# Windowed attention on eight cores: x stacked on the rows, slices of q and k in pairs, transposes by sets, and a loop of products at the start

## The chip, the cores and the metric

One Trainium2 chip, all 8 cores, no traffic between them. Each core has TensorE (PE; PEld is its weight load), VectorE (DVE), ScalarE (ACT), GpSimd (POOL) and SyncE (SP, which issues DMAs). The metric is the device time in microseconds (us) of the slowest core; each kernel was run three times.

## The reference

x is (4, 192, 192, 64). It is normalised by groups of two channels over the whole image, rolled by (-4, -4), cut into windows of 64 consecutive tokens, and put through attention with 8 heads of 64 and a learned table `pos_emb`; the result is added to x.

```python
q = x_inp @ Wq                                  # 64 -> 512, x_inp is (nw, 64, 64)
kv = x_inp @ Wkv                                # 64 -> 1024
k, v = jnp.split(kv, 2, axis=-1)
q = q.reshape(nw, HEADS, L, DH) * SCALE         # a reshape, not a split by channel
...
sim = jnp.einsum('bhid,bhjd->bhij', q, k) + pos_emb
attn = jax.nn.softmax(sim, axis=-1)
out = jnp.einsum('bhij,bhjd->bhid', attn, v)
out = out.reshape(nw, L, HEADS * DH)
out = out @ Wo + bo
...
x = x + _L0_conv_ref(_gn(x), ...)
```

## The kernel before, in words

A core has half an image: two sets of windows, one in partitions 0 to 63, the other in 64 to 127 (`SETS`). A **slot** is 2 x 2 windows (two sets, two windows `w`); a **step** is three slots (`TILES`), a pair of steps shares its q and k. There are 24 steps and 72 slots, and one more turn of the step loop that finishes the last.

At first all of x (own half and other half) is loaded in 18 pieces of 512 KB for the statistics (`bn_stats`, L567), two tiny products sum them over the groups (L705, L708), and six idle products follow (`keep_clock`, L702). The weights and x are split in a high and a low f16 part (`w_qkv[:, 0]`, `w_qkv[:, 1]`; `x_hl[:, ., 0]`, `x_hl[:, ., 1]`), so that a projection is x_hi w_hi + x_lo w_hi + x_hi w_lo. A step of x is normalised on DVE (L591), rounded to its high part on ACT (L435), and its low part is made on POOL (L374).

Per step TensorE does, each into a pair of PSUM banks:
- three tiles of v, 6 products each (64 rows x 128 columns of the array, 512 columns streamed; `project_v`, L719)
- eight slices of q or k, 12 products each (64 x 64 quarters of the array, four of them at once, 384 columns streamed; `project_qk`, L730)
- three `scores` (L765) and three `weigh` (L798): 32 fp32 products of 64 x 64 each, which the trace shows as x64
- three `transposes` of a slot's probabilities (L779): 8 fp32 products over the whole array, 128 columns streamed
- one `output` (L815): 32 fp32 products, shown as x64, 192 columns streamed.

The ring has four pairs of banks (`PAIRS`), used in the order of a table that `ring_uses` writes out by hand; TensorE waits (`wait_banks`) until the use four before has been read out. ACT reads out all v, all q and one k in four, and the transposed probabilities and the outputs; it also does the exponentials. DVE reads out the other k, adds positions (L621), takes maxima (L630) and sums (L642), inverts them, and finishes a step (`finish`, L661). POOL subtracts maxima (L346), halves the terms of one window's sum (L356), and makes probabilities (L365). Every engine's order in a step is written out by hand at the end of its block. SP loads x by pairs of steps, turns v through DMAs (`turn_v`, L301), stores y and loads the residual.

## Time and profile before

| | us |
|---|---|
| median of 3 runs (lowest, highest) | 535.75 (532.38, 551.34) |
| the profiled execution, device time | 533.21 |
| its span on the slowest core (6); the fastest core (4) | 531.4; 522.8 |
| PE, ACT, DVE, POOL busy on core 6 | 457.6; 406.3; 386.5; 364.5 |

The profile is that of core 6. Its busy shares by fortieths of the span show TensorE nearly idle for the first three (the loading of x for the statistics), then at eight to nine tenths or more until the last one. The chain that ended last is 79% TensorE, spread over all its six kinds of work. Steps begin where `output` of the step before ends; 21 such starts from 91.31 to 481.34 us give 20 whole steps. A matmul's busy time is modelled and overlaps the next one's, so the time that a group of products takes is read from its start to the start of the next group.

### The profile page before, as it was taken

The page shows a single profiled execution, that of the slowest core. Times are in us where ns is not written, and L with a number is a line of the kernel's source. Part 1 is how long each engine was busy: PE and PEld are TensorE (multiplying, and loading weights), DVE is VectorE, ACT ScalarE, POOL GpSimd, SP SyncE. Part 2 cuts the span into 40 slices and gives each one's busy share as a digit, 9 for nine tenths or more (in the row PEclk, how much of TensorE's full clock was granted, in tenths as well). Part 3 has the DMA queues.
Part 4 walks back from the last instruction along what each step waited for, and adds up shares of the span by engine and source line. Part 5 has one row for each costly group of instructions (what it writes and reads, how often), then busy time and mean ns, then how long its engine had stood idle before and what let it go on. Part 6 is the DMA issues. An engine that isn't in the chain of part 4 may idle for free.

```text
span 531.4 us, 31724 instructions; the slowest of 8 cores (522.8 to 531.4 us)
## 1 busy us (share of the span) xinstructions
PE 457.6 (86%) x14074; PEld 345.3 (65%) x14074; DVE 386.5 (73%) x765; ACT 406.3 (76%) x847; POOL 364.5 (69%) x390
## 2 busy tenths in 40 slices
PE   0008889999989899999999899899999999999875
PEld 0003557777667577677777677676777777777764
DVE  2973698867867777778977867876877787776771
ACT  0106779978879879888998798797898888788663
POOL 0002188778769768779777777777877977777891
PEclk9999999999999999999999999999999999999999
DMA  8991541552443452453353354244244325225410
GB/s 221 342 315 51 149 123 49 138 148 67 124 125 91 122 146 68 123 152 84 104 152 96 90 152 119 81 138 133 86 120 135 93 81 152 75 81 152 112 44 32
DMA packets 40713, 64.70 MB, mean 122 GB/s; under 512 B 5632, under 2 KB 36352, under 8 KB 40576
## 3 DMA queue, kind: packets, MB, share of 16 engines
q1 hardware_dynamic: 38880, 61.36, 41.2%
q8 instruction: 111, 1.82, 1.5%
q10 hardware_dynamic: 1696, 1.31, 1.0%
q14 instruction: 26, 0.21, 0.1%
HBM read 20.19 MB, written 4.72 MB: 47 GB/s over the span
## 4 chain that ended last, share of the span: by engine, by line
PE 79%; DMA 5%; issue 5%; POOL 4%; ACT 4%; DVE 3%; POOLq 0%; ACTq 0%; SPq 0%; DVEq 0%
PE ring L730 18%; PE ring L798 13%; PE ring L815 13%; PE ring L779 13%; PE ring L765 13%; PE ring L719 9%; DMA k_sb<-x_ch 5%; POOL probs L365 2%; DVE stats L567 2%; POOL e_in L346 1%; ACT q_sb L450 1%; ACT pt_sb L504 0%; POOL e_half L356 0%; ACT v_tok L474 0%; ACT e_sb L494 0%
## 5 line engine op out<-in xcount | busy, mean ns | idle before, releaser
L346 POOL TENSOR_TENSOR e_in<-s_pos,row_max 128x512 f32<-128x512 f32 x144 | 148.2, 1043 | 47.8 <-DVE row_max L630 44.6
L365 POOL TENSOR_TENSOR probs<-e_sb,row_inv 128x512 f32<-128x512 f32 x144 | 147.1, 1042 | 0.8 <-DVE row_inv L648 0.8
L730 PE MATMUL ring<-x_hl,w_qkv 64*64 64x384 f16 x2304 | 121.0, 327 | 7.9 <-issue 6.6
L517 ACT ACTIVATE o_sb<-ring 128x512 f32<-128x512 f32 x144 | 79.0, 608 | 39.8 <-PE ring L798 39.1
L621 DVE TENSOR_TENSOR s_pos<-ring,pos_up 128x512 f32<-128x512 f32 x144 | 92.5, 683 | 22.5 <-PE ring L765 22.5
L474 ACT ACTIVATE v_tok<-ring 128x512 f32<-128x512 f32 x144 | 78.9, 608 | 28.4 <-PE ring L719 19.8
L494 ACT ACTIVATE e_sb<-e_in 128x512 f32<-128x512 f32 x144 | 92.4, 666 | 8.1 <-POOL e_in L346 8.1
L356 POOL TENSOR_TENSOR e_half<-e_sb 128x256 f32<-128x256 f32 x72 | 52.6, 731 | 64.0 <-ACT e_sb L494 63.9
L798 PEld LDWEIGHTS ring<-pt_sb,v_sb 64*64 64x64 f32 x4608 | 75.9, 135 | 29.4 <-issue 28.0
L606 DVE COPY k_sb<-ring 128x384 f32<-128x384 f32 x144 | 71.3, 550 | 31.2 <-PE ring L730 31.1
L798 PE MATMUL ring<-pt_sb,v_sb 64*64 64x64 f32 x4608 | 85.5, 221 | 9.2 <-issue 8.0
L630 DVE TENSOR_REDUCE row_max<-s_pos 128x8 f32<-128x512 f32 x144 | 93.2, 675 | 0.0
L765 PEld LDWEIGHTS ring<-k_sb,q_sb 64*64 64x64 f32 x4608 | 78.7, 135 | 16.9 <-issue 11.8
L730 PEld LDWEIGHTS ring<-x_hl,w_qkv 64*64 64x64 f16 x2304 | 62.0, 107 | 38.2 <-issue 18.3
L765 PE MATMUL ring<-k_sb,q_sb 64*64 64x64 f32 x4608 | 82.8, 219 | 2.8 <-issue 1.6
L450 ACT ACTIVATE q_sb<-ring 128x384 f32<-128x384 f32 x192 | 82.4, 516 | 3.3 <-PE ring L730 3.3
L779 PE MATMUL ring<-ident,probs 128*128 128x128 f32 x576 | 78.6, 279 | 6.4 <-POOL probs L365 5.5
L504 ACT ACTIVATE pt_sb<-ring 128x512 f32<-128x512 f32 x144 | 81.9, 654 | 1.0 <-PE ring L779 1.0
L779 PEld LDWEIGHTS ring<-ident,probs 128*128 128x128 f32 x576 | 61.6, 141 | 26.8 <-issue 19.1
L815 PE MATMUL ring<-o_sb,w_out 64*64 64x192 f32 x1536 | 68.2, 325 | 1.8 <-ACT o_sb L517 1.2
L661 DVE SCALAR_TENSOR_TENSOR y_sb<-ring,bo_sb,res 128x192 f32<-128x192 f32 x48 | 17.8, 413 | 63.7 <-PE ring L815 63.7
L815 PEld LDWEIGHTS ring<-o_sb,w_out 64*64 64x64 f32 x1536 | 59.0, 133 | 7.5 <-issue 4.9
(38 smaller groups left out, 281.7 us busy)
## 6 DMA issues: line engine op xcount, KB each, us to landing
v_sb<-v_tok SPq DMA_DIRECT2D x192, 192.0 KB
k_sb<-x_ch SPq DMA_DIRECT2D x18, 512.0 KB, 8.2
x_in<-x_pairs SPq DMA_DIRECT2D x12, 384.0 KB, 4.3
res<-x_out SPq DMA_DIRECT2D x24, 192.0 KB, 3.5
out<-y_sb SPq DMA_DIRECT2D x24, 192.0 KB, 3.6
k_sb<-wkv ACTq DMA_DIRECT2D x2, 256.0 KB, 10.3
k_sb<-wq ACTq DMA_DIRECT2D x2, 128.0 KB, 7.7
e_in<-pos ACTq DMA_DIRECT2D x2, 128.0 KB, 7.4
```

The costliest lines, as they stand in the source:

```text
L346: pool.tensor_tensor(e_in[:, w], s_pos[:, w], row_max[:, w, :, None].broadcast_to([P, HEADS, L]), ALU.subtract).then_inc(sub_made, 1)
L365: pool.tensor_tensor(probs[:, par, :, w, :], e_sb[:, par, w], row_inv[:, par, w, :, None].broadcast_to([P, HEADS, L]), ALU.mult).then_inc( ...
L450: nc.scalar.activation(head_rows(q_sb, pair, st, s), tokens_of(banks_of(use)[st]), ACT.Copy).then_inc(free_of(use), 1)
L494: nc.scalar.activation(e_sb[:, slot % 2, w], e_in[:, w], ACT.Exp, scale=1.0 / SIM_UP).then_inc(exp_made, 1)
L504: nc.scalar.activation(pt_sb[:, half * HALF:(half + 1) * HALF, :], banks_of(use)[half][:, :].rearrange("p (h i) -> p h i", h=HALF), ACT.Co ...
L621: nc.vector.tensor_tensor(s_pos[:, w].rearrange("p h (t s) -> p h t s", s=SLICES), banks_of(use)[w][:, :].rearrange("p (h s t) -> p h t s" ...
L630: nc.vector.reduce_max(row_max[:, w], s_pos[:, w], AX.X).then_inc(max_made, 1)
L730: last = mm(banks_of(use)[st][w * DH:(w + 1) * DH, 0:PAIR_TOK], w_qkv[r, w_part, col:col + DH], x_hl[r, pair % 2, x_part].rearrange("p (a ...
L765: last = mm(banks_of(use)[w][st * L:(st + 1) * L, h * L:(h + 1) * L], q_sb[r, pair % 2, st, tile, h, :], k_sb[r, pair % 2, st, tile, h, :] ...
L779: last = nc.tensor.transpose(banks_of(use)[half][:, h * P:(h + 1) * P], probs[:, slot % 2, half * HALF + h].rearrange("p w j -> p (w j)"), ...
L798: last = mm(banks_of(use)[w][st * DH:(st + 1) * DH, h * L:(h + 1) * L], v_sb[r, step % 2, h, tile, st, :], pt_sb[r, h, st * L:(st + 1) * L ...
L815: last = mm(banks_of(use)[st][w * C:(w + 1) * C, 0:SET_TOK], w_out[r, s, :], o_sb[r, s, w].rearrange("p a h t -> p (a h t)"), start=s == 0 ...
```

## The change

1. **x stacked on the rows.** A step of x is loaded twice, once into each half of the partitions, with both sets side by side (`x_in` is now [128, 2, SETS, 384]). In `x_hl` the rows of one half hold the high part and those of the other the low part of the same set, and the weights were already held twice. So one product over all 128 rows gives (x_hi + x_lo) w_hi, and products over 64 rows add x_hi w_lo: 4 products for a tile of v where there were 6, 8 for a slice of q or k where there were 12. `normalise` and `high_part` work on 768 columns where they worked on 384; `low_part` is made in two halves, set 1 on POOL and set 0 on DVE (64 partitions x 384 each). x is loaded by steps.
2. **Slices in pairs.** `project_qk` takes two slices: first the 128-row products of both, then the 64 x 64 ones of both.
3. **Transposes by sets.** Each head's probabilities are transposed for each set alone, 64 rows x 128 columns of the array with 64 columns streamed: 16 products where there were 8. A bank holds one set; `weigh` waits for both.
4. **New order of a step** on all engines, new tables `AHEAD` and `FIRST`, one semaphore per window where there was one for both, and one fill per use. DVE reads out one slice of q or k in each third and one tile of v; ACT reads two tiles of v and five slices.
5. **At the start.** The tables `pos`, `wo`, `bo` are loaded from SP behind the first x, not from ACT; `pos_up` is made on POOL; ACT's load of the exponential's table comes after the first two `high_part`; TensorE runs a loop of 2 x 112 x 4 products of 64 x 64 (fp32) from the time that `ident` is there.

The diff, cut to its core:

```diff
-AHEAD = (("v", 0), ("v", 1), ("q", 0), ("k", 0), ("v", 2), ("q", 1), ("k", 1), ("k", 2), ("q", 2), ("q", 3), ("k", 3))
+AHEAD = (("v", 0), ("q", 0), ("k", 0), ("v", 1), ("q", 1), ("k", 1), ("k", 2), ("q", 2), ("v", 2), ("k", 3), ("q", 3))
...
-            def load_x(pair):
-                sp.dma_start(x_in[:, pair % XBUF], x_pairs[pair]).then_inc(x_loaded[pair % XBUF], 16)
+            def load_x(step):
...
+                for copy in range(2):
+                    sp.dma_start(x_in[copy * C:(copy + 1) * C, step % XBUF].rearrange("p a n -> p (a n)"),
+                                 x_steps[step]).then_inc(x_loaded[step % XBUF], 16)
...
-            act.wait_ge(pos_loaded, SETS * 16)
-            nc.scalar.activation(pos_up[:, :, :], pos_raw[:, :, :], ACT.Copy, scale=SIM_UP).then_inc(pos_made, 1)
-            act.wait_ge(gn_made, 1)
-            nc.scalar.activation(gn_v[:, :], gn_s[:, :], ACT.Exp)
...
+            pe.wait_ge(ident_made, 2)
+            with nc.Fori(0, WARM_TURNS, 1, engines=(mybir.EngineType.PE,), hint_back_edge=True,
+                         head_slot={mybir.EngineType.PE: 0}):
+                for _ in range(WARM_PRODUCTS):
+                    for row, col in CORNERS:
+                        r, c = (slice(i * C, (i + 1) * C) for i in (row, col))
+                        mm(ring[1][row][c, 0:C], ident[r, 0:C], ident[r, 0:C], start=True, stop=True)
...
+                for st in range(SETS):
+                    mm(banks_of(use)[st][:, :], x_hl[:, (step // 2) % 2, st, at:at + P],
+                       w_qkv[:, 0, 2 * INNER:3 * INNER], start=True, stop=False)
+                for st in range(SETS):
+                    r = slice(st * C, (st + 1) * C)
+                    last = mm(banks_of(use)[st][:, :], x_hl[r, (step // 2) % 2, st, at:at + P],
+                              w_qkv[r, 1, 2 * INNER:3 * INNER], start=False, stop=True)
...
+                for use in uses:
+                    wait_banks(pe, use)
                     for st in range(SETS):
+                        for w in range(WIN):
+                            mm(banks_of(use)[st][w * DH:(w + 1) * DH, 0:PAIR_TOK], weights(slice(0, P), 0, use),
+                               window(slice(0, P), use, st, w), start=True, stop=False)
+                for use in uses:
                     for st, w in CORNERS:
...
+                        last = mm(banks_of(use)[st][w * DH:(w + 1) * DH, 0:PAIR_TOK], weights(r, 1, use),
+                                  window(r, use, st, w), start=False, stop=True)
...
+                for h in range(HEADS):
+                    for st in range(SETS):
+                        r = slice(st * L, (st + 1) * L)
+                        last = nc.tensor.transpose(banks_of(use)[st][:, h * L:(h + 1) * L],
+                                                   probs[r, slot % 2, h].rearrange("p w j -> p (w j)"), ident[r, r])
...
+                scores(slot)
                 project(part(step, 0))
-                scores(slot)
-                project(part(step, 1))
+                project(part(step, 1), part(step, 2))
                 weigh(slot - 3)
-                project(part(step, 2))
                 transposes(slot - 2)
 
+                scores(slot + 1)
                 project(part(step, 3))
-                scores(slot + 1)
-                project(part(step, 4))
+                project(part(step, 4), part(step, 5))
                 weigh(slot - 2)
-                project(part(step, 5))
                 transposes(slot - 1)
-                project(part(step, 6))
-                project(part(step, 7))
-
+
+                project(part(step, 6), part(step, 7))
                 scores(slot + 2)
+                project(part(step, 8))
                 weigh(slot - 1)
-                project(part(step, 8))
-                project(part(step, 9))
-                project(part(step, 10))
+                project(part(step, 9), part(step, 10))
                 transposes(slot)
                 output(step - 1)
```

TensorE at the end of a step before, in the order of issue: the last four products of a slice, the transposes, the first of `output` (an entry is a line, its operation, out<-in, and the output's shape).

```order
L730 MATMUL ring_1<-x_hl,w_qkv 64x384
L730 MATMUL ring_0<-x_hl,w_qkv 64x384
L730 MATMUL ring_1<-x_hl,w_qkv 64x384
L779 MATMUL ring_0<-ident,probs 128x128 x4
L779 MATMUL ring_1<-ident,probs 128x128 x4
L815 MATMUL ring_0<-o_sb,w_out 64x192
```

TensorE of the changed kernel in a step's first third: the last of `scores`, a tile of v, the first of a pair of slices.

```order
L838 MATMUL ring_1<-k_sb,q_sb 64x64
L766 MATMUL ring_0<-w_qkv,x_hl 128x512
L766 MATMUL ring_1<-w_qkv,x_hl 128x512
L770 MATMUL ring_0<-w_qkv,x_hl 128x512
L770 MATMUL ring_1<-w_qkv,x_hl 128x512
L790 MATMUL ring_0<-x_hl,w_qkv 64x384 x2
L790 MATMUL ring_1<-x_hl,w_qkv 64x384 x2
L790 MATMUL ring_0<-x_hl,w_qkv 64x384 x2
L790 MATMUL ring_1<-x_hl,w_qkv 64x384 x2
L795 MATMUL ring_0<-x_hl,w_qkv 64x384
L795 MATMUL ring_1<-x_hl,w_qkv 64x384
```

Before, v and slices were six and twelve products of one shape of the array (L719, L730); now each has two shapes, L766 and L790 over 128 rows, L770 and L795 over 64. The transposes now come alone between `weigh` and `scores`, or at the end as here:

```order
L795 MATMUL ring_1<-x_hl,w_qkv 64x384
L854 MATMUL ring_0<-ident,probs 128x64
L854 MATMUL ring_1<-ident,probs 128x64
L854 MATMUL ring_0<-ident,probs 128x64
L854 MATMUL ring_1<-ident,probs 128x64
L854 MATMUL ring_0<-ident,probs 128x64
```

Here five of the 16 are shown; the output is half as wide, and neighbours go to the two banks in turn.

DVE before, the last third of a step: two slices of k, positions, sums and maxima, inverses, `finish`.

```order
L606 COPY k_sb<-ring_1 128x48x8
L621 TENSOR_TENSOR s_pos<-ring_0,pos_up 128x512
L621 TENSOR_TENSOR s_pos<-ring_1,pos_up 128x512
L642 TENSOR_REDUCE row_sum<-e_sb 128x8
L630 TENSOR_REDUCE row_max<-s_pos 128x8 x2
L642 TENSOR_REDUCE row_sum<-e_half 128x8
L648 RECIPROCAL row_inv<-row_sum 128x16
L661 SCALAR_TENSOR_TENSOR y_sb<-ring_0,bo_sb,res 128x192
```

DVE of the changed kernel, the last third:

```order
L657 TENSOR_TENSOR s_pos<-ring_0,pos_up 128x512
L635 TENSOR_SCALAR v_tok<-ring_0 128x8x64
L635 TENSOR_SCALAR v_tok<-ring_1 128x8x64
L667 TENSOR_REDUCE row_max<-s_pos 128x8
L679 TENSOR_REDUCE row_sum<-e_half 128x8
L679 TENSOR_REDUCE row_sum<-e_sb 128x8
L615 COPY k_sb<-ring_0 128x48x8
L615 COPY k_sb<-ring_1 128x48x8
L667 TENSOR_REDUCE row_max<-s_pos 128x8
L686 RECIPROCAL row_inv<-row_sum 128x16
L602 TENSOR_TENSOR x_hl<-x_in,x_hl 64x384
L699 SCALAR_TENSOR_TENSOR y_sb<-ring_0,bo_sb,res 128x192
```

A tile of v (L635, two reads) and the low part of x (L602) have come in, one slice of k has moved behind the first maximum, and the two maxima are apart.

## Rows read from the trace of the kernel before

**Rows 1.** Stretches: us, busy of PE, PEld, DVE, ACT, POOL; clock, DMA share, GB/s.

```profile
91.31:481.34 390.03, 375.10 (x11722) 285.42 (x11722) 298.70 (x599) 331.36 (x699) 301.58 (x319) 1.00 0.42 114
...
306.84:325.34 18.50, 18.50 (x589) 14.06 (x590) 14.99 (x31) 16.55 (x36) 15.20 (x17) 1.00 0.42 117
325.34:345.77 20.43, 18.79 (x591) 14.03 (x590) 14.95 (x32) 16.65 (x36) 15.18 (x17) 1.00 0.43 117
```

**Rows 2.** Timeline of TensorE in one step: start us, us, what, count.

```profile
306.84 2.83 PE L815 MATMUL ring<-o_sb,w_out 64*64 64x192 f32 x64
309.60 0.82 PE L719 MATMUL ring<-w_qkv,x_hl 64*128 64x512 f16 x6
310.35 1.16 PE L765 MATMUL ring<-k_sb,q_sb 64*64 64x64 f32 x64
...
313.18 0.67 PE L730 MATMUL ring<-x_hl,w_qkv 64*64 64x384 f16 x12
313.78 1.09 PE L779 MATMUL ring<-ident,probs 128*128 128x128 f32 x8
314.80 0.68 PE L730 MATMUL ring<-x_hl,w_qkv 64*64 64x384 f16 x12
315.31 1.10 PE L765 MATMUL ring<-k_sb,q_sb 64*64 64x64 f32 x64
316.35 0.82 PE L719 MATMUL ring<-w_qkv,x_hl 64*128 64x512 f16 x6
...
320.70 1.10 PE L765 MATMUL ring<-k_sb,q_sb 64*64 64x64 f32 x64
321.63 1.10 PE L798 MATMUL ring<-pt_sb,v_sb 64*64 64x64 f32 x64
...
325.32 2.83 PE L815 MATMUL ring<-o_sb,w_out 64*64 64x192 f32 x64
```

**Rows 3.** Timeline of weight loads, two overlapping cuts at the start of a slot's transposes.

```profile
255.47 0.14 PEld L779 LDWEIGHTS ring<-ident,probs 128*128 128x128 f32 x1 [0.30 <-issue]
...
255.47 0.20 PEld L779 LDWEIGHTS ring<-ident,probs 128*128 128x128 f32 x2 [0.30 <-issue]
```

**Rows 4.** Waits, 91.31 to 481.34 us: who, for whom, us in total, times, longest.

```profile
DVE y_sb L661 <- PE ring L815: 47.8, 20, 3.0
...
DVE s_pos L621 <- PE ring L765: 14.6, 21, 1.4
...
PE ring L798 <- issue: 7.2, 7, 1.4
PE ring L730 <- issue: 6.6, 8, 1.7
```

**Rows 5.** Groups by line and shape, same stretch: busy, mean ns, idle before.

```profile
L621 DVE TENSOR_TENSOR s_pos<-ring,pos_up 128x512 f32<-128x512 f32 x120 | 77.0, 683 | 14.6 <-PE ring L765 14.6
...
L474 ACT ACTIVATE v_tok<-ring 128x512 f32<-128x512 f32 x120 | 65.7, 607 | 23.6 <-PE ring L719 16.2 <-DMA v_sb<-v_tok 7.3
...
L374 POOL TENSOR_TENSOR x_hl<-x_in,x_hl 128x384 f16<-128x384 f32 x18 | 16.5, 917 | 0.0
...
L435 ACT ACTIVATE x_hl<-x_in 128x384 f16<-128x384 f32 x18 | 10.1, 562 | 0.0
L591 DVE TENSOR_SCALAR x_in<-x_in,gn_tab 128x384 f32<-128x384 f32 x18 | 9.7, 539 | 0.0
```

**Rows 6.** Timeline of all engines at the start.

```profile
1.18 0.29 POOL L338 TENSOR_SCALAR_AFFINE_SELECT ident<-ident 128x128 f32<-128x128 f32 x1 [0.24 <-POOL ident L336]
...
40.41 0.59 PE L705 MATMUL ring<-gn_own,e_sb 128*128 128x2 f32 x2 [40.41 <-DVE gn_own L571]
...
42.01 2.72 PE L702 MATMUL ring<-w_qkv 128*128 128x512 f16 x6
...
42.81 1.65 DVE L591 TENSOR_SCALAR x_in<-x_in,gn_tab 128x384 f32<-128x384 f32 x4
...
44.52 1.75 ACT L435 ACTIVATE x_hl<-x_in 128x384 f16<-128x384 f32 x4
...
46.17 2.75 PE L719 MATMUL ring<-w_qkv,x_hl 64*128 64x512 f16 x12 [1.44 <-POOL x_hl L374]
```

More of the change, by code:

```diff
@@ L49 @@
 UNIT_TOK = L // SLICES
-HALF = HEADS // 2
 SET_TOK = TILES * L
@@ L292, in turn_v @@
             def turn_v(step):
-                wait_read(sp, ("v", step, TILES - 1))
+                for tile in range(TILES):
+                    wait_read(sp, ("v", step, tile))
                 if step >= 2:
@@ L646, in inverses @@
                     return
-                wait(dve, sum_made, of_pair(slot, 1))
+                for made in sum_made:
+                    wait(dve, made, slot + 1)
                 nc.vector.reciprocal(row_inv[:, slot % 2], row_sum[:, :, :]).then_inc(inv_made, 1)
@@ L745, in project @@
+                    last.then_inc(ring_filled, 1)
+            def project(*uses):
+                if uses[0] is None:
+                    return
+                if uses[0][0] == "v":
+                    use, = uses
+                    _, step, tile = use
+                    if tile == 0:
+                        for made in x_made:
+                            wait(pe, made, step + 1)
+                    wait_banks(pe, use)
                     project_v(use)
                 else:
-                    project_qk(use)
+                    if any(s == 0 for _, _, s in uses):
+                        for made in x_made:
+                            wait(pe, made, 2 * uses[0][1] + 2)
+                    project_qk(uses)
```

386 lines of the change are left out of this document (201 added, 185 removed).

## The prediction, made before the changed kernel ran

> **What bounds the kernel now.** I read the busy time by stretches first. Over 20 whole steps (91.31 to 481.34 us) TensorE is busy 375.1 of 390.0 us, at a granted clock of 1.00; ACT 331.4, POOL 301.6, DVE 298.7 [rows 1]. A step takes 390.03 / 20 = 19.50 us. Two steps side by side show what it is made of: one takes 18.50 us and TensorE is busy in all of it, the next takes 20.43 with 18.79 busy, while the other engines do the same work in both [rows 1]. So TensorE's own work sets the step, and waits add 19.50 - 18.48 = 1.02 us to it (18.48 is the start of one output to the start of the next, 325.32 - 306.84 [rows 2]). The table of waits names most of them: 7.2 + 6.6 = 13.8 us in 20 steps, 0.69 a step, are "issue", where TensorE stands in the middle of a group and waits for no other engine [rows 4]. The remaining 0.33 a step are short waits for other engines.
>
> The timeline of that step gives the price of each kind of work, from start to start [rows 2]: output 2.76, a tile of v 0.75, scores 0.93 to 1.10, a slice 0.51 to 0.60, transposes 1.02. Two things are to be seen. First, a slot's transposes are paced by streamed columns: eight in 1.09, of which the first takes its load along, so about 0.109 each for 128 columns. Scores stream 64 columns, 64 products in groups of four at once, 0.93 / 16 = 0.058 per group. Second, the same work costs more where the shape of the array changes behind it: scores before weigh (same shape) 0.93, scores before v 1.04; a slice before scores 0.51, before transposes 0.60. A change of shape costs 0.09 to 0.11. The Trainium skill says the same (TensorEngine Tiling (Array Packing), Tiling Modes, Key Properties): changing the tiling mode, not just the tile, drains TensorE. It speaks against this change, which changes shapes more often; the rows give the price.
>
> **The change part by part.**
>
> *Transposes by sets.* 16 products of 64 columns over half the rows each. Two neighbours sit in different halves of the rows and write different banks, as two products of v do, so I take eight groups of two at the pace of scores: 8 x 0.058 = 0.47 against 8 x 0.109 = 0.87. That is -0.40 a slot, -1.20 a step. The weights are still 128 columns wide, so a load must not take longer than 0.058. The rows show it near that: the first two loads of a slot end within 0.20 where one takes 0.14, so a second is begun 0.06 after the first [rows 3]. Lower bound -1.20; upper bound 0.0 (loads set the pace as now).
>
> *x stacked, slices in pairs.* By streamed columns nothing is won. A slice before is 12 products on quarters of the array, four at once: three rounds of 384 columns. Now it is four products over 128 rows and 64 columns, two at once, and four on quarters: again three rounds. v before: three rounds of 512, two at once; now two whole-array products one after the other and one round of two. So 0 from columns, and what changes is how often the shape does. Before, I count 12 changes a step in the written order (into and out of each v, into and out of each transposes). Now 20: three more inside v, four inside the pairs, and one from weigh into the last pair. 8 x 0.11 = +0.88 a step (bounds 0.5 to 1.4: 0.06 to 0.17 each, the latter being scores with a change on both sides, 1.10, against 0.93 [rows 2]).
>
> TensorE's step by this: 18.48 - 1.20 + 0.88 = 18.16.
>
> *More work on DVE and ACT.* DVE, busy 14.99 in the step without waits [rows 1], gets: normalise over 768 columns, +0.54 (539 ns for 384 [rows 5]); the low part of one set, between 0.51 (the add of 512 columns takes 683 ns, by three quarters) and 0.92 (POOL's price for the same shape), I take 0.51; a tile of v, two reads of 512 columns at 0.683 = 1.37. Its three slices stay three. Sum 17.4. ACT loses a tile of v (2 x 0.607) and gets 0.56 for the wider high part: 16.55 - 1.21 + 0.56 = 15.9. POOL's low part covers half the partitions, but as many columns: 15.2. So DVE has 0.75 us of air in 18.16 where it had 3.5. I set the new order against this, with these durations: positions of a slot are read about 1.1 after scores begin, q's first slice at 3.0, v's last tile at 12.4, finish at 18.1 of 18.2. Each read came out before the bank was wanted again, with 0.2 to 0.6 us to spare, so I charge nothing for it and keep the 1.02 of waits. The stall that is late next, if this fails, is DVE's.
>
> *Loads.* x comes twice, 384 KB more per pair of steps, while the DMA share is 0.42 [rows 1] and SP issues it a step ahead: nothing, unless TensorE's "issue" waits grow with it. v's last tile is read later in the step; its turn has until the next step but one.
>
> *The start.* Normalise begins at 42.81; the first high part only at 44.52, because ACT makes `pos_up` and loads the exponential's table first [rows 6]. Now it can start when the first step is normalised, at 42.81 + 2 x 0.41 = 43.63; it takes about 0.9, the low part 0.9 behind it, so v starts near 45.5 instead of 46.17: -0.6. The products at the start run at the lower clock: six of 512 columns in 2.72 (0.45 each, the pace of 1.2 GHz), and the first 12 of v in 2.75, where a step does six in 0.75 [rows 2, 6]. If the loop keeps TensorE at the upper level, v and the first slices gain up to 1.9; I take 1.3, as the read-outs behind them follow closely. The tables no longer stand beside the last pieces of x, but the loop's instructions do: I take -0.6. Together -2.5.
>
> *The loop* issues 2 x 112 x 4 = 896 products, 28 times as many as scores. At their pace it takes 28 x 0.93 = 26 us, from 1.5 to 27.5, well before the statistics are wanted at 40.41 [rows 2, 6]. At half that pace it ends at 53.6.
>
> **Sum.** The shorter step is worth 0.32 us in about 22 steps, -7.0, the start -2.5: 533.2 - 9.5 = 523.7 for the profiled execution, which lies 0.5% below the median of its three runs. I say 523.
>
> **The rivals.**
>
> 1. *DVE becomes the bound.* It waits 47.8 us for the output and 14.6 for scores in 20 steps [rows 4], 3.1 a step, and part of that is built into the order: finish can't start before output ends, and scores follow 1.1 later. With 17.4 of work plus 2.0 of such waits a step takes 19.4, as now, and only the start is won: 531. For it: air of 0.75. Against it: most of the old wait was DVE arriving early.
>
> 2. *Loads set the pace of the transposes* (slower). If loads in the two row halves go one behind the other, 16 x 0.06 = 0.96 a slot, +0.09 instead of -0.40; the step is 18.48 + 0.27 + 0.88 + 1.02 = 20.65, +1.15 in 22 steps: 533.2 + 25 - 2.5 = 556. It decides from a load of 0.109 per pair on. Against it: rows 3, and the loads of four quarters begin together in scores, where a group of four takes 0.058. The Trainium skill's rule (TensorE: Matmul & The Clock Gate, LDWEIGHTS) is that a load takes its columns divided by 1.2, whatever the rows: an estimate of 107 ns for 128 columns, by which the transposes would gain nothing even with both halves loading at once; rows 3 show 60.
>
> 3. *Products over 128 rows and 64 columns don't run two at once* (slower). A slice gains two rounds of 0.16 (0.51 / 3, less the seam): 8 x 0.32 = +2.6 a step, 523 + 57 = 580. Against it: quarters with the same rows and different columns take different streams at once today.
>
> 4. *The loop ends late.* From a mean of (40.4 - 1.5) / 28 = 1.39 us per 64 products on, each further 0.1 costs 2.8 us; at the lower clock all through, 13 us. A middle case of +8 gives 531.
>
> 5. *The waits go too.* Slices and transposes no longer stand between weigh and scores, and if the "issue" waits shrink to a third with the other waits gone, the step is 18.4: 533.2 - 24 - 2.5 = 507.
>
> **How the numbers follow.** The forecast 0.52, its own range 512 to 534 (shape changes at 0.5 to 1.4 a step are -8 to +11 over 22 steps, the start another 3 either way); rival 1 0.20; rival 2 0.12; rival 3 0.03; rival 4 0.05; rival 5 0.08. Two per cent, about what a measurement of this kernel can tell from no change, is 525.0 below and 546.5 above the median. Of the forecast some 0.34 lies under 525: faster 0.34 + 0.08 = 0.42; same 0.18 + 0.20 + 0.05 = 0.43; slower 0.12 + 0.03 = 0.15. The range reaches down to rival 5 and up past rivals 1 and 4: 507 to 540.
>
> **What the profile would show.** Right: transposes of a slot 0.55 to 0.70 us from start to start in place of 1.02; a pair of slices 1.1 to 1.3, a tile of v 0.85; a step without waits near 18.2; DVE busy over 17 a step; the first v at about 45.5 and at the pace of a later one. Wrong: transposes near 1.0 (rival 2); a pair of slices over 1.6 (rival 3); TensorE waiting for DVE's read-outs in most steps (rival 1); the first statistics product after 41 us (rival 4). What would make the number wrong with the steps right is the "issue" waits, which no row ties to an engine.

## The result, and the profile after

The changed kernel takes 552.79 us (median of 10 runs); the kernel before took 532.7 beside it, on the same chip. The ratio is 1.040, with a 95% interval of 1.036 to 1.044: slower, where 523 was forecast. The profiled execution took 558.91 us, its span is 557.0 on core 7. In some executions the cores of one die run at a lower granted clock and the time is some per cent longer: the ratios leave these out, and for e7, whose profile is such a one, the table below has the cores 0 to 3, which were not touched.

Where the time went is read by cutting both slowest cores at the same three places: the first statistics product, the first output, and the 21st.

| stretch | before | after | difference |
|---|---|---|---|
| up to the first statistics product | 40.41 | 64.17 | +23.8 |
| from there to the first output | 50.9 | 53.8 | +2.9 |
| 20 steps | 390.0 | 384.8 | -5.2 |
| from the 21st output to the end | 50.1 | 54.3 | +4.2 |

The sum is +25.7, and the spans differ by 25.6. By this cut the start alone is nearly the whole loss; e1 below shows what taking the loop out gives back. By the medians of all eight cores (table below) the 20 steps gain 2.0 us, not 5.2. The start answers to [rows 6]; this is TensorE's timeline at the start of the changed kernel (start us, us, what, count, idle time ahead and its releaser).

```profile
2.06 3.69 PE L750 MATMUL ring<-ident 64*64 64x64 f32 x127 [2.06 <-POOL ident L347]
10.61 3.69 PE L750 MATMUL ring<-ident 64*64 64x64 f32 x128 [4.87 <-issue]
...
24.43 3.50 PE L750 MATMUL ring<-ident 64*64 64x64 f32 x128 [2.90 <-issue]
...
46.10 3.74 PE L750 MATMUL ring<-ident 64*64 64x64 f32 x129 [4.04 <-issue]
50.10 14.13 PE L750 MATMUL ring<-ident 64*64 64x64 f32 x896 [0.26 <-issue]
64.17 0.38 PE L753 MATMUL ring<-gn_own,e_sb 128*128 128x2 f32 x2
...
69.22 1.01 PE L766 MATMUL ring<-w_qkv,x_hl 128*128 128x512 f16 x2 [2.41 <-POOL x_hl L383]
```

The loop's first turn runs in seven blocks of 128 products (as the trace counts them, two for each that is issued), and ahead of each later block TensorE stands for 2.9 to 4.9 us on "issue". The second turn, the same 896 entries, runs without a stop in 14.13 us. The statistics had been ready since 42.29: DVE's own table of waits from 40 to 70 us shows what the loop cost.

```profile
DVE gn_dev L573 <- PE ring L753: 22.3, 1, 22.3
```

The stretches of core 7 (as [rows 1]: us, busy of PE, PEld, DVE, ACT, POOL; clock, DMA share, GB/s): the first turn, the second turn, 20 steps, a step without waits, what is behind the 21st output.

```profile
0.00:50.00 50.00, 25.40 (x896) 24.21 (x896) 26.14 (x40) 4.05 (x3) 0.68 (x6) 0.82 0.84 241
50.00:64.30 14.30, 14.20 (x897) 14.14 (x898) 0.00 (x0) 0.00 (x0) 0.00 (x0) 0.93 0.00 0
117.93:502.74 384.81, 369.28 (x11446) 269.07 (x11447) 348.91 (x658) 320.84 (x661) 316.79 (x320) 1.00 0.45 124
137.25:155.30 18.05, 18.05 (x576) 13.22 (x578) 17.42 (x34) 16.02 (x35) 15.89 (x17) 1.00 0.49 136
502.74:557.00 54.26, 40.23 (x1357) 33.36 (x1356) 29.54 (x60) 29.13 (x55) 34.65 (x37) 0.91 0.30 84
```

During the first turn the DMA engines are busy 0.84 of the time and the blocks take 3.5 to 3.7 us; in the second turn nothing is loaded, and 128 products take 14.13 / 7 = 2.02. The step without waits is 18.05 us (18.48 before). Its timeline, against [rows 2]:

```profile
140.87 0.60 PE L766 MATMUL ring<-w_qkv,x_hl 128*128 128x512 f16 x2
141.41 0.39 PE L770 MATMUL ring<-w_qkv,x_hl 64*128 64x512 f16 x2
141.73 0.84 PE L790 MATMUL ring<-x_hl,w_qkv 128*64 128x384 f16 x8
142.50 0.52 PE L795 MATMUL ring<-x_hl,w_qkv 64*64 64x384 f16 x8
142.85 1.10 PE L871 MATMUL ring<-pt_sb,v_sb 64*64 64x64 f32 x64
143.88 0.71 PE L854 MATMUL ring<-ident,probs 64*128 64x64 f32 x16
144.52 1.16 PE L838 MATMUL ring<-k_sb,q_sb 64*64 64x64 f32 x64
```

From start to start: a tile of v 0.86, a pair of slices 1.12, transposes 0.64 in place of 1.02. The waits in the same 20 steps, against [rows 4]:

```profile
PE ring L838 <- issue: 11.7, 16, 1.3
...
PE ring L871 <- issue: 3.6, 5, 1.9
...
DVE y_sb L699 <- PE ring L888: 1.9, 3, 0.9
```

DVE's wait for the output is gone (47.8 to 1.9), as it has more to do; that for the scores grew from 14.6 to 25.6. TensorE's "issue" waits are 15.3 us in 20 steps where they were 13.8. DVE's new prices, against [rows 5] (groups by line and shape, same stretch: busy, mean ns, idle ahead):

```profile
L602 DVE TENSOR_TENSOR x_hl<-x_in,x_hl 64x384 f16<-64x384 f32 x19 | 25.6, 1346 | 0.6
...
L589 DVE TENSOR_SCALAR x_in<-x_in,gn_tab 128x768 f32<-128x768 f32 x18 | 12.1, 670 | 0.0
```

The 1,346 ns of the low part (L602) are not its work alone. At 84.08 us, with nothing running on POOL, it takes 0.55; in the 20 steps it begins each time about 0.1 us behind an entry of POOL that runs on beside it, and takes 1.34 to 1.35 (timeline of all engines). No run takes the two apart.

```profile
84.08 0.55 DVE L602 TENSOR_TENSOR x_hl<-x_in,x_hl 64x384 f16<-64x384 f32 x1
...
139.08 1.04 POOL L355 TENSOR_TENSOR e_in<-s_pos,row_max 128x512 f32<-128x512 f32 x1 [0.53 <-DVE row_max L667]
139.19 1.34 DVE L602 TENSOR_TENSOR x_hl<-x_in,x_hl 64x384 f16<-64x384 f32 x1
```

The last lines of the timeline show the end. Before, the last output took 2.83 us and the last weighted sums 1.16; here 5.40 and 1.99, and in the last 12 us (545 to 557) the granted clock was 0.63.

```profile
545.27 1.99 PE L871 MATMUL ring<-pt_sb,v_sb 64*64 64x64 f32 x64 [1.27 <-ACT pt_sb L503]
548.45 5.40 PE L888 MATMUL ring<-o_sb,w_out 64*64 64x192 f32 x64 [1.19 <-ACT o_sb L514]
```

### The profile page after: what moved, and what is told of

Same layout as the page of the kernel before. It is cut to its first block, busy times and chain, and to the rows that moved or that the text cites. A ratio compares the mean times of both kernels' runs of the same rounds, so it can differ in the third digit from the quotient of the medians.

```text
span 557.0 us, 34953 instructions; the slowest of 8 cores (542.8 to 557.0 us)
## 1 busy us (share of the span) xinstructions
PE 494.0 (89%) x15530; PEld 363.8 (65%) x15530; DVE 446.8 (80%) x835; ACT 394.3 (71%) x800; POOL 382.6 (69%) x391
## 4 chain that ended last, share of the span: by engine, by line
PE 85%; issue 9%; DVE 3%; ACT 2%; POOL 1%; ACTq 0%; DVEq 0%; POOLq 0%
PE ring L871 14%; PE ring L790 13%; PE ring L838 13%; PE ring L888 12%; PE ring L854 8%; PE ring L795 8%; PE ring L750 7%; PE ring L766 7%; PE ring L770 4%; DVE s_pos L657 1%; ACT pt_sb L503 1%; DVE row_max L667 1%; DVE q_sb L615 0%; ACT o_sb L514 0%; ACT q_sb L449 0%
## 5 line engine op out<-in xcount | busy, mean ns | idle before, releaser
L355 POOL TENSOR_TENSOR e_in<-s_pos,row_max 128x512 f32<-128x512 f32 x144 | 157.4, 1093 | 67.6 <-DVE row_max L667 62.7
L374 POOL TENSOR_TENSOR probs<-e_sb,row_inv 128x512 f32<-128x512 f32 x144 | 153.4, 1084 | 5.2 <-DVE row_inv L686 4.9
L657 DVE TENSOR_TENSOR s_pos<-ring,pos_up 128x512 f32<-128x512 f32 x144 | 91.8, 679 | 27.5 <-PE ring L838 26.2
L790 PE MATMUL ring<-x_hl,w_qkv 128*64 128x384 f16 x768 | 83.2, 335 | 1.4 <-ACT v_tok L469 0.8
L383 POOL TENSOR_TENSOR x_hl<-x_in,x_hl 64x384 f16<-64x384 f32 x24 | 22.6, 941 | 83.3 <-ACT x_hl L435 83.3
L469 ACT ACTIVATE v_tok<-ring 128x512 f32<-128x512 f32 x98 | 53.4, 604 | 36.1 <-PE ring L770 22.6
L449 ACT ACTIVATE k_sb<-ring 128x384 f32<-128x384 f32 x136 | 60.9, 517 | 2.7 <-PE ring L795 0.3
L750 PE MATMUL ring<-ident 64*64 64x64 f32 x1792 | 39.5, 267 | 24.7 <-issue 22.6
L750 PEld LDWEIGHTS ring<-ident 64*64 64x64 f32 x1792 | 38.2, 181 | 25.9 <-issue 25.9
L854 PE MATMUL ring<-ident,probs 64*128 64x64 f32 x1152 | 51.7, 230 | 3.7 <-issue 2.6
L790 PEld LDWEIGHTS ring<-x_hl,w_qkv 128*64 128x64 f16 x768 | 34.8, 109 | 27.1 <-issue 13.4
```

The costliest lines, as they stand in the source:

```text
L355: pool.tensor_tensor(e_in[:, w], s_pos[:, w], row_max[:, w, :, None].broadcast_to([P, HEADS, L]), ALU.subtract).then_inc(sub_made[w], 1)
L374: pool.tensor_tensor(probs[:, par, :, w, :], e_sb[:, par, w], row_inv[:, par, w, :, None].broadcast_to([P, HEADS, L]), ALU.mult).then_inc( ...
L657: nc.vector.tensor_tensor(s_pos[:, w].rearrange("p h (t s) -> p h t s", s=SLICES), banks_of(use)[w][:, :].rearrange("p (h s t) -> p h t s" ...
L750: mm(ring[1][row][c, 0:C], ident[r, 0:C], ident[r, 0:C], start=True, stop=True)
L790: mm(banks_of(use)[st][w * DH:(w + 1) * DH, 0:PAIR_TOK], weights(slice(0, P), 0, use), window(slice(0, P), use, st, w), start=True, stop=F ...
L854: last = nc.tensor.transpose(banks_of(use)[st][:, h * L:(h + 1) * L], probs[r, slot % 2, h].rearrange("p w j -> p (w j)"), ident[r, r])
```

## The experiments

The runs were made in four groups, each on one chip, and each ratio is to the kernel before on that chip. The table has medians of the eight cores, in us, read from TensorE's timelines; for e3 and e7, where every step has waits, the shortest step is not one without waits.

| kernel | ratio (95%) | first statistics product | from it to the first output | mean step (shortest) | 21st output to TensorE's end |
|---|---|---|---|---|---|
| before, shown ahead | | 40.8 | 50.7 | 19.15 (18.48) | 47.2 |
| e8 before again | | 42.1 | 50.0 | 19.39 (18.48) | 47.4 |
| changed | 1.040 (1.036-1.044) | 63.9 | 52.3 | 19.05 (18.05) | 50.8 |
| e1 no loop | 1.017 (1.007-1.027) | 42.4 | 54.4 | 19.36 (18.05) | 51.5 |
| e2 before, with the loop | | 63.4 | 49.2 | 19.54 (18.48) | 48.1 |
| e3 before, transposes by sets | 1.024 (1.018-1.030) | 42.6 | 50.3 | 19.84 (18.59) | 49.8 |
| e4 one turn | 1.023 (1.017-1.028) | 51.2 | 53.9 | 19.24 (18.12) | 50.5 |
| e5 seven turns of 256 | 1.006 (1.001-1.011) | 43.9 | 53.7 | 19.17 (18.05) | 50.9 |
| e6 no loop, first slices in pairs | | 42.1 | 53.5 | 19.25 (18.05) | 51.0 |
| e7 e3, spread | 1.019 (1.010-1.028) | 42.1 | 49.8 | 19.75 (18.54) | 50.1 |
| e10 no loop, whole transposes | 1.020 (1.014-1.026) | 40.7 | 55.7 | 19.43 (19.19) | 49.6 |
| e11 no loop, single slices | 1.042 (1.035-1.049) | 40.8 | 55.2 | 19.88 (19.03) | 51.2 |
| e12 e5 + halves + pairs | 1.003 (0.999-1.007) | 43.4 | 52.5 | 18.95 (18.05) | 49.0 |
| e13 e12 + work in the tail | 0.998 (0.994-1.002) | 43.8 | 52.5 | 19.05 (18.05) | 47.1 |
| e14 e13 without the loop | 1.002 (0.998-1.007) | 40.8 | 53.2 | 19.16 (18.05) | 47.4 |

### The loop: e1, e2, e4

e1 takes the loop out of the changed kernel, e2 puts it into the kernel before, e4 leaves one turn of it.

```diff
# e1 (e2 adds the same lines to the kernel before)
-            with nc.Fori(0, WARM_TURNS, 1, engines=(mybir.EngineType.PE,), hint_back_edge=True,
...
# e4
-WARM_TURNS = 2
+WARM_TURNS = 1
```

e1: 

> The changed kernel without the loop of products at the start. Theory A (the loop is the whole loss): the first statistics product, which came at 64.17 us, comes when the statistics are there, at 41 to 42.5, so the time falls by about 22 us, to 529 to 533, level with the kernel before; the steps stay at 19.2 us. Theory B (the loss lies in the other edits, and the loop only fills time that something else needs): the time stays above 545.

e2: 

> The kernel before with the loop added and nothing else. Theory A: the first statistics product comes at about 64 us instead of 40.4, and the time rises by 22 to 24 us, to 555. Theory B: under 540.

e4: 

> The changed kernel with one turn of the loop, 112 x 4 products, and so with no jump back. In the changed kernel the first turn ran 128 products of the trace at a time in 3.7 us and then stood for 3 to 5 us, seven times, up to 50 us. If the stalls come from the loads of x that fill the DMA engines (share 0.84), the one turn still ends near 50, the first statistics product comes 8 us late, and the time is 539. If they come from the loop (its jump back takes the place of the next instructions), a turn takes 7 x 3.7 = 26 us, ends at 28, and the time is that without the loop, about 531.

Without the loop the first statistics product is back at 42.4 us, and 1.040 becomes 1.017. That is some 12 us of the 21.5 by which the start moved: behind it the first output comes 2.1 us later, the 20 steps take 6.2 more and the tail 0.7 (table). So theory A of e1 held for the start and missed the time (544.7 us, not 529 to 533). Most of the longer steps are TensorE's "issue" waits: from 118 to 480 us their mean over the eight cores is 10.0 us in the changed kernel and 15.5 in e1; why is open. With the loop the kernel before has its first statistics product at 63.4 too (the three runs, 567.7 to 573.6 us where 555 was expected, are too few for a ratio). So the loop delays the statistics by 21 to 23 us whatever follows it. One turn still ends at 51: it, too, comes in seven blocks with stops of 2.5 to 6.1 us, so the stops do not come from the jump back (its time, 549.8 us, is above the 539 expected, as e1's is above 533). Core 7 of e4 (timeline):

```profile
46.97 3.69 PE L750 MATMUL ring<-ident 64*64 64x64 f32 x128 [4.42 <-issue]
50.97 0.58 PE L753 MATMUL ring<-gn_own,e_sb 128*128 128x2 f32 x2 [0.31 <-issue]
```

e1 also shows that the rest of the change is no gain: 1.7% slower, with a shorter step where nothing waits (18.05 for 18.48) and a mean step no shorter (19.36; 19.15 and 19.39 before).

### Why it is late: e5, e9

e5 runs the same 1,792 products as seven turns of 256 (two blocks). e9 keeps the loop, and lets the loads of x, tables and weights wait for its end.

```diff
# e5
-WARM_TURNS = 2
-WARM_PRODUCTS = 112
+WARM_TURNS = 7
+WARM_PRODUCTS = 32
# e9
+            sp.wait_ge(loop_done, 1)
...
+            act.wait_ge(loop_done, 1)
...
+            mm(ring[1][0][0:C, 0:C], ident[0:C, 0:C], ident[0:C, 0:C], start=True, stop=True).then_inc(loop_done, 1)
```

e5: 

> The changed kernel with the same 1,792 products of the loop, but in seven turns of 256 instead of two of 896. In the changed kernel the first turn ran in seven blocks of 128 products with idle stretches of 3 to 5 us between them, and the second without one. Theory A (the loop is late because each block of its instructions has to be fetched while the loads of x, the weights and the tables take the DMA engines): two blocks are fetched once, so one or two such gaps remain; 256 products at 3.6 us per 128 and 1,536 at 14.1/896 us each are 7.2 + 24.2 = 31 us, so the loop ends at 37 to 43 us, the first statistics product stands at 41 to 44 us, and the time is 1.00 to 1.02 of before. Theory B (the gaps come from the products themselves or from their count at the lower clock): the loop ends after 50 us as it did, and the time stays above 1.025 of before.

e9: 

> The changed kernel, but the loads of x, the tables and the weights begin only when the loop has ended (the total time is longer by that wait, and is not what is looked at). In the changed kernel the first turn of 896 products took from 1.9 to 50 us, with six idle stretches of 2.9 to 4.9 us put down to issue, and the DMA engines were busy for 0.84 of that time. Theory A (the loads delay the fetching of the loop's instructions): with the DMA engines idle, each idle stretch is under 1.5 us and the first turn takes 20 to 34 us (seven blocks at 2.0 us at the upper or 3.6 at the lower clock, and the rest of the stretches). Theory B (the stretches lie in the instructions' own supply, loads or not): the stretches stay at 2.5 to 5 us and the first turn at 45 to 50 us.

e5, core 0: two stops, and then 1,536 products in 26.2 us with none, though the DMA engines are busy 0.95 of the first 46 us. What has once been run in the loop is not waited for again. The loop now ends as the statistics come.

```profile
10.35 3.51 PE L750 MATMUL ring<-ident 64*64 64x64 f32 x128 [4.61 <-issue]
18.23 0.26 PE L750 MATMUL ring<-ident 64*64 64x64 f32 x1 [4.37 <-issue]
18.76 26.20 PE L750 MATMUL ring<-ident 64*64 64x64 f32 x1536 [0.26 <-issue]
45.28 0.38 PE L753 MATMUL ring<-gn_own,e_sb 128*128 128x2 f32 x2 [0.33 <-DVE gn_own L570]
```

e9, core 1 (timeline, then the stretch 0 to 28 us): with the DMA engines at 0.02 the stops shrink to 1.4 to 1.7 us, but do not vanish. A block comes every 3.5 to 3.75 us where it came every 6.5 to 7.6 under the loads.

```profile
8.90 2.09 PE L753 MATMUL ring<-ident 64*64 64x64 f32 x128 [1.67 <-issue]
12.65 2.09 PE L753 MATMUL ring<-ident 64*64 64x64 f32 x128 [1.66 <-issue]
16.12 2.09 PE L753 MATMUL ring<-ident 64*64 64x64 f32 x128 [1.38 <-issue]
...
27.62 14.84 PE L753 MATMUL ring<-ident 64*64 64x64 f32 x896 [0.31 <-issue]
```

```profile
0.00:28.00 28.00, 16.21 (x920) 15.21 (x924) 0.51 (x2) 0.00 (x0) 0.68 (x6) 1.00 0.02 4
```

So both theories hold in part: the first turn takes 25.6 us, but the stops remain. The instructions have a supply of their own, slower than these products run (2.09 us a block), and the loads halve it.

The trace also shows this supply itself, as packets of the DMA queue q8, `instruction`. In e9, core 1, 0 to 28 us, it has seven packets of 16 KB, one ahead of each block, and they are all that moves (GB/s in 40 slices of 0.7 us); the changed kernel has the same seven from 0 to 50 us, and none while the second turn runs.

```profile
GB/s 0 0 0 23 0 0 0 0 0 23 0 0 0 0 23 0 0 0 0 23 0 0 0 0 23 0 0 0 0 23 0 0 0 0 0 23 0 0 0 0
...
q8 instruction: 7, 0.11, 1.7%
```

```profile
q8 instruction: 7, 0.11, 1.0%
```

By the packets' times a block begins 1.3 to 1.6 us after its packet has landed, and a packet takes 0.9 to 1.4 us, with the loads as without. What differs is when it starts: 1.0 to 1.5 us after the block before it began in e9, 3.8 to 5.9 under the loads. The loads hold up the start of the packet and not its transfer.

The Trainium skill (Runtime: NRT & Kernel Launch, Instruction fetch mechanics) says that instructions are brought by DMA in blocks of 256, which fits 128 products with their 128 weight loads, and that crossing to a new block is mostly hidden. These rows differ: it is hidden only where a block runs longer than the next one takes to come.

### The same supply in the steps: e3, e7, e8, e10, e11

e3 is the kernel before with the transposes by sets alone; e7 parts scores and weighted sums in it; e10 takes the sets away from e1; e11 takes the pairs away from e1; e8 is the kernel before once more.

```diff
# e3 on the kernel before (e10 is the reverse, on e1)
-                    for h in range(HALF):
-                        last = nc.tensor.transpose(banks_of(use)[half][:, h * P:(h + 1) * P],
...
+                    for st in range(SETS):
+                        r = slice(st * L, (st + 1) * L)
+                        last = nc.tensor.transpose(banks_of(use)[st][:, h * L:(h + 1) * L],
...
# e7 on e3
-                weigh(slot - 1)
                 project(part(step, 8))
+                weigh(slot - 1)
# e11 on e1, at four places
-                project(part(step, 1), part(step, 2))
+                project(part(step, 1))
+                project(part(step, 2))
```

e3: 

> The kernel before with the transposes by sets and nothing else of the change. The group of transposes took 1.02 us before and 0.64 in the changed kernel; if TensorE stays the bound, a step loses 3 x 0.38 = 1.14 us, 22 steps 25 us: 508. Rival: weigh now waits for both read-outs of a slot, and ACT (16.5 us of a step) has less air, so that half comes back as waits: 520. If the shorter transposes are hidden anyway: 533.

e7: 

> The kernel before with the transposes by sets (alone 1.024 of before), and with the eighth part of a step's projections moved between the scores of one slot and the weighted sums of another, so that these two do not stand next to each other on TensorE. Theory A (the transposes by sets lost because the dense stretch of small products, scores next to weighted sums, runs faster than TensorE's instructions arrive): the idle time put down to issue falls from 1.6 to 1.9 us a step toward the 0.4 to 0.7 of the kernel before, and the time falls to 0.99 to 1.01 of before. Theory B (the number of instructions in a step alone sets how long TensorE waits for them, 1,220 against 1,172): the idle time stays above 1.3 us a step and the time at 1.015 to 1.03.

e8: 

> The kernel before once more, for a trace from the same chip: by both theories a step of 19.2 to 19.6 us, idle time put down to issue of 0.4 to 0.8 us a step, the first statistics product at 40 to 41 us, the first output 50 to 52 us behind it.

e10: 

> The changed kernel without the loop (alone 1.017 of before), and with the transposes over the whole array, 8 of 128 columns a slot in place of 16 of 64 by sets. Theory A (what the rows of a step without waits show is also what a step gains): three slots at 1.02 in place of 0.64 us make the step without waits 18.05 + 1.14 = 19.2 us and the mean step 20.0 to 20.5, so the time rises by 3 to 4.5% to 1.045 to 1.06 of before. Theory B (TensorE's instructions arrive at a rate of their own, and the 24 transposes fewer in a step give back what the columns cost, as the transposes by sets did in the kernel before, which became slower): the idle time put down to issue falls under 0.4 us a step, the mean step is 19.3 to 19.7 and the time 1.01 to 1.03.

e11: 

> The changed kernel without the loop (alone 1.017 of before), and with the eight slices of q and k of a step issued one by one, each with its own two changes of shape, in place of pairs. Theory A (a change of shape costs TensorE what the rows show): two single slices take 2 x 0.73 us, as ahead of the first step, where a pair takes 1.12, so four pairs make the step without waits 18.05 + 1.36 = 19.4 us and the time 1.05 to 1.07 of before. Theory B (the loss of a change is hidden in waits that are there anyway): the mean step stays at 19.3 to 19.7 us and the time at 1.01 to 1.03.

e3 is the surprise: each slot's transposes fall from 1.02 to 0.64, and the kernel becomes 2.4% slower. What came instead is in core 0's waits (96 to 495 us):

```profile
PE ring L796 <- issue: 18.6, 18, 2.8
PE ring L729 <- issue: 7.7, 9, 1.5
PE ring L813 <- ACT q_sb L450: 5.6, 13, 0.5
PE ring L779 <- issue: 3.5, 6, 1.3
PE ring L764 <- issue: 3.3, 9, 0.8
```

33 us of "issue" in place of 14, and 5.6 in which the output waits for ACT, a wait of the kind that the rival named. e7 took the dense neighbours apart: the waits for ACT are gone, but 32.5 us of "issue" stay, so its theory B held. The stretches of 20 steps say why, for e3 (core 0), e10 (core 5) and e11 (core 0):

```profile
95.80:497.20 401.40, 362.25 (x12200) 276.94 (x12201) 299.44 (x599) 332.28 (x699) 301.80 (x319) 1.00 0.41 110
```

```profile
96.20:489.50 393.30, 387.37 (x10961) 283.21 (x10960) 351.94 (x658) 326.77 (x660) 317.26 (x320) 1.00 0.44 121
```

```profile
94.90:494.30 399.40, 388.16 (x11442) 263.03 (x11440) 350.51 (x658) 324.37 (x660) 317.63 (x320) 1.00 0.45 119
```

Products per step and TensorE's busy time per step give the time that 128 products take to run; beside it stands TensorE's idle time in a step (the stretch less the busy time, by 20):

| kernel | products a step | busy, us a step | us per 128 products | idle, us a step |
|---|---|---|---|---|
| e3 | 610 | 18.11 | 3.80 | 1.96 |
| e7 (core 1) | 610 | 18.13 | 3.80 | 1.66 |
| before | 586 | 18.76 | 4.10 | 0.75 |
| changed | 572 | 18.46 | 4.13 | 0.78 |
| e1 (core 2) | 572 | 18.54 | 4.15 | 1.08 |
| e11 | 572 | 19.41 | 4.34 | 0.56 |
| e10 | 548 | 19.37 | 4.52 | 0.30 |

The faster 128 products run, the longer TensorE waits for the next, though not in each row (0.75 to 1.08 near 4.1); e9 saw a block arrive in 3.5 us at the best. That these waits are for instructions is not left to the table: in the seven stretches there are 185 waits put down to "issue", and each ends 1.2 to 1.8 us after a packet of q8 has landed, where such packets come every 4.1 to 4.6 us. So e10 pays 1.14 us a step for its transposes (19.19 against 18.05) and gets nearly all of it back, 0.78 as idle time and the rest in busy time beyond the step without waits: its mean step, 19.43, and its ratio, 1.020, stand beside 19.36 and 1.017 without that cost. Theory B held. e11 stands between its theories: the step without waits is 19.03, and the mean 0.5 longer than e1's. Its timeline shows the size: two singles 0.73 + 0.63, 1.36 in place of 1.12, for two changes of shape more.

```profile
203.64 0.52 PE L782 MATMUL ring<-x_hl,w_qkv 128*64 128x384 f16 x4
...
204.37 0.52 PE L782 MATMUL ring<-x_hl,w_qkv 128*64 128x384 f16 x4
...
205.00 1.10 PE L863 MATMUL ring<-pt_sb,v_sb 64*64 64x64 f32 x64
```

e8 came out as expected but for the first statistics product (42.1 us, not 40 to 41). Its mean step is 0.24 longer than in the trace shown ahead, for the same kernel, so smaller differences between mean steps of two runs say little.

### The start behind the statistics, and the tail: e6, e12, e13, e14

e6 pairs the slices of `FIRST` in e1. e12 does so in e5, and reads the transposes out by halves of the heads over both banks, so that `weigh` can begin after one read-out. e13 adds idle products to the waits of the last three slots; e14 is e13 without the loop.

```diff
# e12 on e5
-                nc.scalar.activation(pt_sb[:, st], banks_of(use)[st][:, :].rearrange("p (h i) -> p h i", h=HEADS),
+                heads = slice(half * (HEADS // 2), (half + 1) * (HEADS // 2))
+                both = ring_pair[use_of[use] % PAIRS]
+                nc.scalar.activation(pt_sb[:, :, heads], both[:, :, :].rearrange("p s (h i) -> p s h i", h=HEADS)[:, :, heads],
...
-                wait_read(pe, ("t", slot))
                 for h in range(HEADS):
+                    if h % (HEADS // 2) == 0:
+                        wait_read(pe, ("t", slot), 1 + h // (HEADS // 2))
# e13 on e12, ahead of the waits of transposes, weigh and output
+                if slot >= SLOTS - 3:
+                    fill(use, 3)
```

e6: 

> The changed kernel without the loop, and with the slices of q and k that are computed ahead of the first step issued in pairs instead of one by one. Without the loop alone the time was 1.017 of before. Theory A (each single slice costs two changes of tile shape, 0.73 us where a pair takes 1.12): 20 or more slices ahead of the first output at 0.17 us less each, the first output 3 to 4 us earlier after the first statistics product, the time 1.007 to 1.013 of before. Theory B (the stretch ahead of the first step is paced by the arrival of x and the read-outs, not by the shapes): no change of that stretch by more than 1 us, the time 1.015 to 1.02 of before.

e12: 

> The changed kernel with the loop in seven turns of 256 products (alone 1.006 of before), the slices ahead of the first step in pairs, and the read-outs of the transposes by halves of the heads over both banks, so that the weighted sums of the first three heads wait for one read-out only, as in the kernel before. Theory A (the longer tail, 50 to 52 us from the last whole step's output on against 47 to 49, comes from the wait for both read-outs): the tail falls to 47 to 49 us, and with 0.7 us at the start the time is 0.995 to 1.003 of before. Theory B (the tail is longer for the doubled number of transposes and lost clock): the tail stays at 50 to 52 us and the time at 1.002 to 1.01.

e13: 

> The kernel with the short loop, the slices ahead of the first step in pairs and the read-outs of the transposes by halves (1.003 of before), and with three or four products of 128 rows, 128 columns and a stream of 512, whose results nobody reads, in each wait of TensorE in the last slots. There the last output took 4.3 to 5.4 us where it took 2.83 before, the last weighted sums 2.0 instead of 1.16, with the granted clock at 0.64. Theory A (the tail is longer by the clock, which falls because TensorE stands idle for 0.8 to 1.2 us at a time): the last output takes 2.8 to 2.9 us, the tail falls by 2.5 to 3 us, the time is 0.995 to 1.000 of before. Theory B (the tail is longer by its waits, and the clock falls whatever TensorE does there): the last output stays over 4 us, the time at 1.000 to 1.006.

e14: 

> The same without the loop. Theory A (the loop gives nothing back, as the start stands on the statistics and then on the single work of the first slots): the first statistics product stands 1 to 2 us earlier, the steps are the same, the time is 0.992 to 0.998 of before and 1 to 2 us under that with the loop. Theory B (the loop's effect reaches into the steps, which took 19.1 us with it and 19.2 to 19.6 without in the runs so far): the steps are 0.1 to 0.3 us longer, 2 to 6 us in all, and the time is 1.000 to 1.008 of before.

e6: 0.9 us less from the statistics to the first output, not 3 to 4 (no ratio: too few runs). The chain of waits of the changed kernel says why: once the first slices are made it lies on DVE, which has the first slots' positions, maxima and read-outs to itself.

```profile
87.31 1.30 DVE s_pos L657 x2
88.64 0.69 DVE row_max L667
89.33 1.02 DVE q_sb L615 x2
```

The tail has two halves. Waiting for one read-out instead of two takes it from 50.9 (e5) to 49.0 (e12); keeping TensorE at work takes it to 47.1 (e13), the value of before. The first step is not the wait alone: in e12 the last output takes 2.83 us on three cores, with tails of 46.6 to 47.7, and 4.3 to 5.2 on the other five, with tails of 48.8 to 51.2; in e5 it takes over 4.2 on all eight. The last rows of e13, core 7, have the old prices:

```profile
525.47 1.19 PE L888 MATMUL ring<-pt_sb,v_sb 64*64 64x64 f32 x64
...
527.86 2.83 PE L908 MATMUL ring<-o_sb,w_out 64*64 64x192 f32 x64 [0.24 <-ACT o_sb L517]
```

So the lower clock there follows from TensorE's idle time. e14 has its statistics 3 us earlier and yet no better time; the step is 0.1 longer and the first output comes 0.7 later after the statistics. Whether a loop that is fetched once gives something back in the steps is not settled: the intervals of e13 and e14 overlap.

e13 is the best version found: 4% faster than the changed kernel, and not to be told from the kernel before (0.994 to 1.002).

## Why the prediction missed

**The step that failed** is "At their pace it takes 28 x 0.93 = 26 us, from 1.5 to 27.5, well before the statistics are wanted at 40.41". The pace itself was nearly right, 2 x 14.13 us for two turns as in the second; but it is the pace of products whose instructions are there. The first turn took 48 us. The term stood at 0 and measured +23.8, as its instructions come in blocks that wait behind the loads (e9) and only the second turn finds them there (e5). The prediction did see the loop's instructions beside x, but took 0.6 off the start all the same and put no delay on the loop. The price given in rival 4 was right: the mean per 64 products is (64.17 - 2.06) / 28 = 2.22 us, 0.83 over 1.39, at 2.8 us for each 0.1 is +23.2. Wrong there were the chance of 0.05 and the middle case of +8: both looked at the clock alone, and no row of before has TensorE running through fresh instructions under full loads. The trace did carry a hint, the "issue" waits in the middle of groups [rows 4], which the prediction named as what could make the number wrong, but only in the steps. It says that no row ties them to an engine; the packets of q8 in that same trace tie all 17 in the 20 steps to the arrival of instructions.

**The start.** v was to begin at 45.5 by an earlier chain behind the statistics. Without the loop it does begin 5.5 us after the first statistics product instead of 5.8, so of the -0.6 half is there. With the loop v begins 5.1 after it, 0.4 earlier still, and to the first output e5 takes 0.7 less than e1, and e13 0.7 less than e14; the two traces of the kernel before differ as much there, so of the 1.3 for the better clock 0.4 is sure. In e5 the first two products of v run at 0.30 each and the next at 0.51 again, behind 2.4 us in which TensorE stands idle. The -0.6 for the tables does not show: without the loop the first statistics product stands at 40.7 to 42.4 in five runs, before at 40.8 and 42.1. From the statistics to the first output it became 2.9 longer all the same. e6 gives single slices 0.9 of that; DVE's larger share, costed at nothing ("air of 0.75"), bounds the first slots, by the chain; how much of the rest it makes was not measured.

**The step.** The wait-free step was forecast at 18.16 and is 18.05. Transposes 0.64, within 0.55 to 0.70; e10 gives them 1.14 a step, against 1.20. A change of shape: e11 has eight more for 0.98, 0.12 each, against 0.11. By the Trainium skill (TensorEngine Tiling (Array Packing), Tiling Modes, Key Properties) a change of mode drains TensorE: the trace agrees. By the Trainium skill's rule for loads (TensorE: Matmul & The Clock Gate, LDWEIGHTS), the estimate of 107 ns for 128 columns, eight pairs of transposes would take 0.86 even with both halves at once: the trace shows 0.64, change of shape included, and differs. Rivals 2 and 3 fell by these rows.

**DVE** is busy 17.42, forecast 17.4, but that the sum came out is luck: the low part costs 1.35, not 0.51 to 0.92, normalising 0.67 for twice the columns, not 1.08, and the remaining 0.4 is that neighbouring entries overlap more in the trace. The low part's work was sized right (0.55 with POOL idle); that it runs beside POOL was not priced. TensorE hardly waits for DVE in the steps, so rival 1 did not come there.

**The waits** were to stay at 1.02 a step. On the slowest core they are 19.24 - 18.05 = 1.19: 0.78 idle, almost all "issue", and 0.41 that TensorE is busy longer than in the step without waits. Before, too, 0.27 of the 1.02 is such busy time; the prediction reads it as short waits for other engines, of which the table has only 3.4 us in 20 steps, of weight loads for DVE. So 20 steps gave 5.2 (2.0 by the medians) and not 6.4. Rival 5 was the wrong way round: a denser step makes these waits longer, as the table of seven kernels shows.

**The tail** was counted as two more steps, -0.6; it became 4.2 longer. That `weigh` now waits for both read-outs was seen and not priced; by e12 it and what it does to the clock are 1.9, and by e13 the rest of the lost clock another 1.9.

## What to carry to other kernels

A long run of small products can be paced by the arrival of its instructions, not by the array: count instructions as well as columns, look at the instruction queue in the trace, and keep the body of a loop short (two blocks meant two stops here, seven blocks six). A saving on TensorE counts only as far as the next block of instructions is there by then; compare the time per 128 products before and after. Fill and tail have their own bounds: price there each wait that a step hides.

## What was not expected of the hardware

- Instructions of TensorE arrive in blocks of 128 products and their loads: one per 3.5 to 3.75 us with the DMA engines at 0.02, one per 6.5 to 7.6 at 0.84. Each is one packet of 16 KB that takes 0.9 to 1.4 us either way; the loads delay its start. A turn of 896 that has run once is not waited for again (14.13 us).
- Transposes that are 0.38 us shorter can make a kernel 2.4% slower (e3).
- DVE subtracts 384 columns over 64 partitions in 0.55 us with POOL idle and in 1.34 to 1.35 where it begins behind an entry of POOL (L602).
- With stops of 1.4 to 1.7 us between blocks the granted clock stayed at 1.00 and a block took 2.09 us (e9); with stops of 2.9 to 4.9 the blocks took 3.5 to 3.7, and the granted clock was 0.54 in the one at 24.43 us and 0.50, the lower level of 1.2 GHz, in the one at 46.10.
